# Local attention over 32 tokens: v as one 128x128 product, arranged by head parity in twelve DMAs a unit

**Trace summary.** How to read it: one execution, slowest core, us unless ns; L and a number is a source line. 1 busy time by engine, 2 the same in 40 slices (tenths; PEclk the granted TensorE clock), 3 DMA queues, 4 the chain that set the end, 5 groups by cost and what they waited for, 6 DMA issues and landing times. The chain is left out here.

```text
span 5461.5 us, 198836 instructions
## 1 busy us (share of the span) xinstructions
PE 4916.6 (90%) x79698; PEld 3224.2 (59%) x79698; DVE 3683.0 (67%) x5907; ACT 3530.5 (65%) x7836; POOL 2977.3 (55%) x3701
## 2 busy tenths in 40 slices
PE   3888879998999989998999899998999878798998
PEld 1333357774777557774777567764777534575675
DVE  2777758873887467864888378755877344793883
ACT  3566658873888558873888378864887333673673
POOL 0000058871888368863888188844887000781880
PEclk7899989998999999999999999999999988999998
DMA  2100021110111111111111011110111100110111
GB/s 88 37 26 25 8 67 39 40 38 25 38 39 39 31 31 39 39 31 31 40 39 40 27 34 40 39 39 23 39 39 38 38 1 27 38 35 19 31 35 39
DMA packets 166650, 192.40 MB, mean 35 GB/s; under 512 B 49711, under 2 KB 119244, under 8 KB 164172
## 3 DMA queue, kind: packets, MB, share of 16 engines
q1 hardware_dynamic: 165708, 179.41, 12.2%
HBM read 44.87 MB, written 8.39 MB: 10 GB/s over the span
## 5 line engine op out<-in xcount | busy, mean ns | idle before, releaser
L795 POOL TENSOR_TENSOR arena<-arena 128x1024 f32<-128x1024 f32 x384 | 904.8, 2356 | 17.6 <-DVE arena L729 5.3
L548 PE MATMUL psum<-arena 128*128 128x512 f32 x1536 | 768.5, 624 | 115.5 <-DVE arena L729 55.9
L801 POOL TENSOR_TENSOR arena<-arena,att_rinv 128x1024 f32<-128x1024 f32 x384 | 730.5, 1902 | 56.8 <-POOL arena L795 2.6
L713 ACT ACTIVATE arena<-psum 64x256 f32<-64x256 f32 x1536 | 581.2, 378 | 263.8 <-PE psum L626 248.7
L439 POOL TENSOR_TENSOR arena<-arena,att_scale_qk 128x352 f32<-128x352 f32 x80 | 71.1, 928 | 1228.6 <-PEq L2128 598.9
L737 DVE TENSOR_REDUCE att_ssq<-arena 128x16 f32<-128x1024 f32 x384 | 464.4, 1209 | 138.6 <-ACT arena L659 138.6
L755 DVE TENSOR_REDUCE att_den<-arena 128x8 f32<-128x512 f32 x384 | 263.5, 686 | 432.9 <-ACT arena L690 432.9
L635 PEld LDWEIGHTS psum<-arena 128*128 128x128 f32 x3072 | 410.5, 196 | 190.1 <-issue 175.1
L729 DVE TENSOR_TENSOR arena<-psum,arena 128x512 f32<-128x512 f32 x768 | 490.9, 681 | 0.0
L342 PE MATMUL psum<-hn,ffn_w 128*114 (+3 forms) x972 | 452.5, 617 | 32.4 <-ACT L360 32.4
L548 PEld LDWEIGHTS psum<-arena 128*128 128x128 f32 x1536 | 269.4, 195 | 358.2 <-issue 290.5
(11 more groups left out here) (206 smaller groups left out, 10316.6 us busy)
## 6 DMA issues: line engine op xcount, KB each, us to landing
arena<-arena SPq DMA_DIRECT2D x768, 64.0 KB, 2.0
arena<-arena SPq DMA_DIRECT2D x1536, 32.0 KB, 1.9
arena<-arena SPq DMA_DIRECT2D x128, 128.0 KB, 2.3
arena<-parts SPq DMA_DIRECT2D x384, 32.0 KB
arena<-in_L_wqkv SPq DMA_DIRECT2D x7, 1536.0 KB, 7.2
xres<-xa SPq DMA_DIRECT2D x32, 256.0 KB, 2.3
parts<-arena SPq DMA_DIRECT2D x16, 384.0 KB, 2.9
arena<-in_L_wo SPq DMA_DIRECT2D x7, 512.0 KB, 7.2
```

Of the source, the lines that this page charges most:

```text
L548: mm = nc.tensor.matmul(ps[:, side, :], s.h[:, tile % NT, :], att.wqkv[:, at:at + GW], start=True, stop=True, skip_group_check=True)
L713: ins = nc.scalar.activation(dst, src, ACT.Copy)
L795: nc.gpsimd.tensor_tensor(flat(s.qkr[:, n % 2, :, :]), flat(s.cos[:, :, :]), flat(s.sin[:, :, :]), ALU.add).then_inc(s.s_rotated, 1)
L801: nc.gpsimd.tensor_tensor(qk, qk, s.rinv[:, :].unsqueeze(2).to_broadcast([P, 2 * GH, HD]), ALU.mult).then_inc(s.s_normalised, 1)
```

**Timings so far.**

- median of 3 runs: 5461.04 us
- the profiled execution, its own time: 5463.28 us
- span of the profile: 5461.5 us
- TensorE products busy: 4916.6 us (90%)
- TensorE weight loads busy: 3224.2 us (59%)
- VectorE busy: 3683.0 us (67%)
- ScalarE busy: 3530.5 us (65%)
- GpSimd busy: 2977.3 us (55%)
- mean granted TensorE clock: 0.947 of full speed
- dynamic DMA queue: 165,708 packets, 179.41 MB, 12.2% of 16 engines

**Computes.**

```python
def attn_layer(x, Wqkv, qs, ksc, Wo):
    b, n, _ = x.shape
    qkv = x @ Wqkv
    q, k, v = jnp.split(qkv, 3, -1)
    q, k, v = (sh(q), sh(k), sh(v))          # (b, heads, n, 64)
    q = l2norm(q) * qs
    k = l2norm(k) * ksc
    ...                                      # rotary position on q and k
    out = local_attention(q, k, v)
    out = out.transpose(0, 2, 1, 3).reshape(b, n, INNER)
    return out @ Wo

def local_attention(q, k, v):
    bq, bk, bv = ...                         # (b, heads, n // 32, 32, 64)
    bk2, bv2 = (look(bk), look(bv))          # the window before, then the own one: 64 keys
    ...
    sim = jnp.einsum('bhwie,bhwje->bhwij', bq, bk2) * QK_SCALE
    sim = jnp.where(mask, -jnp.finfo(sim.dtype).max, sim)
    attn = jax.nn.softmax(sim, -1)
    out = jnp.einsum('bhwij,bhwje->bhwie', attn, bv2)
    return out.reshape(b, h, n, d)
```

**Patch.** The v product of a unit becomes one product of all 128 tokens with 512 columns. ScalarE copies it to a new buffer `vn`, which holds tokens by partition, with a ring of four. Twelve DMAs a unit, where there were six, then build both arrangements from `vn`: four make `vt` (64 partitions each) and eight make `vs` (32 partitions each). `vt` shrinks from four buffers to three, `vs` grows from two to three, and the DMAs of a unit wait for the weighted values three units back, not two. Space for it comes out of `kt`, of whose 3 x 1024 columns 2 x 1024 remain reserved in this block.

```diff
-        self.kt, top = m.carve(top, [P, 3 * 1024])
-        self.vt, top = m.carve(top, [P, self.U, 2, 4, HD])
-        self.vs, top = m.carve(top, [P, 2, 2, 4, HD])
+        self.kt, _ = m.carve(top, [P, 3 * 1024])
+        top += 2 * 1024
+        self.vn, top = m.carve(top, [P, self.U, 2, 4, HD])
+        self.vt, top = m.carve(top, [P, 3, 2, 4, HD])
+        self.vs, top = m.carve(top, [P, 3, 2, 4, HD])
...
-        self.s_v_shifted = [sem(f"band_v_shifted{i}") for i in range(2)]
+        self.s_v_shifted = [sem(f"band_v_shifted{i}") for i in range(3)]
...
-        SHIFTS = 16 * 6
+        SHIFTS = 16 * 12
...
-                eng.wait_ge(s.s_v_shifted[n % 2], SHIFTS * (n // 2 + 1))
+                eng.wait_ge(s.s_v_shifted[n % 3], SHIFTS * (n // 3 + 1))
...
             done(pe, s.s_v_copied, n - 1)
-            for b in range(2):
-                for p in range(2):
-                    at = (2 * G + g) * GW + p * GW // 2
-                    mm = nc.tensor.matmul(ps[HD * p:HD * (p + 1), 2, b * GW // 2:(b + 1) * GW // 2], s.h[:, tile % NT, HD * b:HD * (b + 1)],
-                                          att.wqkv[:, at:at + GW // 2], start=True, stop=True, skip_group_check=True)
-            mm.then_inc(s.s_v_projected, 1)
+            at = (2 * G + g) * GW
+            nc.tensor.matmul(p_v, s.h[:, tile % NT, :], att.wqkv[:, at:at + GW], start=True, stop=True,
+                             skip_group_check=True).then_inc(s.s_v_projected, 1)
 
         def pe_values(pe, n):
-            done(pe, s.s_v_copied, n)
-
             shifted(pe, n)
...
-                        v = s.vt[rows, n % U, b // 2, c, :] if b % 2 else s.vs[rows, n % 2, b // 2, c, :]
+                        v = (s.vt if b % 2 else s.vs)[rows, n % 3, b // 2, c, :]
...
-            done(act, s.s_values_weighted, n - U)
             shifted(act, n - G)
-            nc.scalar.activation(s.vt[:, n % U, :, :, :].rearrange("p b c d -> p (b c d)"), p_v, ACT.Copy).then_inc(s.s_v_copied, 1)
+            nc.scalar.activation(s.vn[:, n % U, :, :, :].rearrange("p b c d -> p (b c d)"), p_v, ACT.Copy).then_inc(s.s_v_copied, 1)
...
-            done(sp, s.s_values_weighted, n - 2)
+            done(sp, s.s_values_weighted, n - 3)
             for p in range(2):
-                first, second = slice(HD * p, HD * p + 32), slice(HD * p + 32, HD * (p + 1))
-                sp.dma_start(s.vs[first, k % 2, :, :, :], s.vt[first, k, :, :, :]).then_inc(s.s_v_shifted[k % 2], 16)
-                sp.dma_start(s.vs[second, k % 2, 1, :, :], s.vt[second, k, 0, :, :]).then_inc(s.s_v_shifted[k % 2], 16)
-                sp.dma_start(s.vs[second, k % 2, 0, :, :], s.vt[second, before, 1, :, :]).then_inc(s.s_v_shifted[k % 2], 16)
+                half, first, second = (slice(HD * p + lo, HD * p + hi) for lo, hi in ((0, HD), (0, 32), (32, HD)))
+                signal = s.s_v_shifted[n % 3]
+                for b in range(2):
+                    sp.dma_start(s.vt[half, n % 3, b, :, :], s.vn[HD * b:HD * (b + 1), k, p, :, :]).then_inc(signal, 16)
+                    sp.dma_start(s.vs[first, n % 3, b, :, :], s.vn[HD * b:HD * b + 32, k, p, :, :]).then_inc(signal, 16)
+                sp.dma_start(s.vs[second, n % 3, 1, :, :], s.vn[32:HD, k, p, :, :]).then_inc(signal, 16)
+                sp.dma_start(s.vs[second, n % 3, 0, :, :], s.vn[P - 32:P, before, p, :, :]).then_inc(signal, 16)
...
-                        nc.vector.memset(band.kt[:, :], 0.0)
-                        nc.vector.memset(band.vt[:, :, :, :, :], 0.0)
+                        nc.vector.memset(band.kt[:, 0:2 * 1024], 0.0)
+                        nc.vector.memset(band.vn[:, :, :, :, :], 0.0)
```

More of the change, by code:

```diff
@@ L832, in _ @@
                     sp_shift(sp, n)
-                shifted(sp, UNITS - 2)
-                shifted(sp, UNITS - 1)
+                for n in range(UNITS - 3, UNITS):
+                    shifted(sp, n)
             @block.tensor
```

**Estimate beforehand.** SyncE's queue was taken to bound the kernel: a layer costs 64 x 8.03 - 9 = 505 us instead of 470, six layers 210 us more, 5461 + 210 = 5671 us. Range 5510 to 5790.

**After the run.** The kernel now needs 8.7% more time.

The changed kernel took 5935.64 us (median of four runs, 5931.19 to 5938.67), the kernel before on the same terms 5458.76 us: a ratio of 1.0875, 95% interval 1.0857 to 1.0894, or 477 us more. The direction was forecast, the size was not: 5670 us had been expected, 5790 us at most.

A forecast was written before the change was run, and what follows sets the result against it.

The forecast's parts named there:

- SyncE's queue becomes the limit, since twelve issues don't fit into a unit.: In the six local-attention layers, twelve issues need 7.62 us a unit, more than TensorE's 7.34 us, so SyncE's queue limits.
- The single product saves TensorE 0.1 us a unit, 38 us in all, if nothing rises above it.: On TensorE, one 512-column product (0.98 us) replaces four v products (1.08 us together), saving 38 us over 384 units.
- Longer issues add some 0.4 us to twelve of 0.635 us, so a unit takes 8.03 us.: On SyncE's queue, long issues like one of 1.12 us add some 0.4 us per twelve, giving about 8.0 us a unit.
- Some 9 us a layer stay hidden because the queue may fall behind.: Values come 19 us after their v, issuing and landing take 10, so the ring of three hides some 9 us a layer.
- The issues might last less than 0.6 us, so that twelve fit.: Strongest rival: twelve new issues fit into 7.2 us, TensorE stays the limit, 5423 us; chance of faster 0.06.

**Why the prediction had the direction right and the size wrong.**

The main cause, shown by runs: SyncE issues the DMAs of a unit one after another at about 0.72 us each, and twelve of them need 8.64 us where the kernel before, at TensorE's pace, took 7.36 us a unit. With its six DMAs cut into twelve, and bytes, buffers and products unchanged, the kernel before took 5927 us, against 5936 us of the changed kernel; cut into ten, it took 5481 us, and uncut 5456 us.

- *SyncE's queue becomes the limit, since twelve issues don't fit into a unit.* Right. The queue's 1172 us of waits for the weighted values vanished, and from the start of a layer to its end the issues follow each other with no pause longer than 0.5 us.
- *The single product saves TensorE 0.1 us a unit, 38 us in all, if nothing rises above it.* The size came out, in part by luck, and it is worth nothing here. With only eight of the twelve DMAs issued the kernel took 5418 us, 38 us under the kernel before; with all twelve TensorE waits anyway. But the forecast took 1.08 - 0.98 us from the durations of rows, and the row of the single product lasts 1.13 us. From start to start the product saves 0.05 to 0.06 us, and the transposes behind it, which the forecast did not name, save as much.
- *Longer issues add some 0.4 us to twelve of 0.635 us, so a unit takes 8.03 us.* This is the step that failed. The twelve issues alone, 7.62 us, were right (a median of 0.59 us and 0.04 us to the next, after as before); the addition for the long ones was not. A burst of six with one issue of 1.12 us had been read, 0.53 us more than usual, which doubled is 1.06 us; it was then cut to 0.4 us with no row behind the cut. Summed over all issues of the block, the time above 0.59 us in those that last longer than 0.7 us is 184 us before (0.48 us per six) and 376 us after (0.98 us per twelve). With twice the 0.48 us the sum is 7.62 + 0.96 = 8.58 us, near the 8.64 us measured, and it could be had from the trace before. The miss is 0.61 us a unit, 234 us over 384 units.
- *Some 9 us a layer stay hidden because the queue may fall behind.* Mis-sized too. From the end of a layer's last issue to the first product of the phase behind it, 11.6 us passed before and 8.8 us after, on average over the six layers: 2.8 us are hidden, 6.2 us a layer less than forecast, 37 us in all. Why it is no more was not tested. The two misses are 271 us together; the pace before was 7.36 us a unit and not 7.34, which takes 8 us off, and the forecast sum of 5671 us lies 265 us under the measured 5936 us. From the first product of a layer to that of the phase behind it the layers took 498.6 us before and 577.8 us after; six times the difference is 475 of the 477 us.
- *The issues might last less than 0.6 us, so that twelve fit.* This way to a faster kernel did not come: the median issue of the block is 0.59 us before and after, and two halves cut out of one DMA, 16 partitions each, take 1.22 us together.

The row of waits that grew most, 805 us of ScalarE's copy of v for the DMAs, shows the limit's effect and not a second cause. With one more buffer for v the row vanished, 421 us of the same waiting turned up in front of TensorE's weighted values, and the kernel took 5940 us.

From one issue to the next SyncE takes 0.72 us on average, and a DMA of the block lands 1.9 to 2.0 us after its issue began (medians, kernel before). The landings overlap while the issues don't, so twelve issues set the time of the block. The Trainium skill says, in DMA: Bandwidth & Descriptors, section "Issuing engines are not separate DMA queues", that issuing from several engines at once only saves the sequencer's time to initiate a DMA, which is usually small beside the DMA itself. On that size this trace disagrees: 0.72 us are over a third of 2.0 us. What a second issuing engine would give back here was not run.

**What to carry to other kernels.**

Count the DMAs that one queue issues in one period of a pipeline, multiply by the mean time from one issue to the next (with the long ones among them, over many periods and not from one burst), and compare with the period. Here eight issues (5.8 us of 7.36) cost nothing that was seen, ten (7.2 us) cost 24 us of 5456, and twelve (8.64 us) became the period. Where a wait has grown, ask which resource has no pause left before adding a buffer; here the buffer only moved the wait. Few large DMAs beat many small ones here not by bytes, since halved DMAs cost the same to issue: with its DMAs cut in half and equal bytes the kernel before was 471 us slower. The Trainium skill, in DMA: Bandwidth & Descriptors, section "Rules for kernel authors", advises joining many small transfers into one large one, and that run agrees.

**What the runs showed of the hardware.**

In this block an issue on SyncE's queue had one price over all sizes tried: a median of 0.59 us for 16, 32 or 64 partitions and for 16, 32 or 64 KB, with some 0.04 us to the next, and 0.51 to 0.54 us where the queue had waited for something just before. It isn't the price of every issue: elsewhere in the changed kernel 384 loads of 32 KB from a DRAM tensor (`parts`) have a median of 0.30 us, on the same queue. What makes the difference was not tested. In this block about one issue in nine is longer than 0.75 us (267 of 2304 before, 503 of 4608 after), up to 2.0 and 2.3 us. What makes these long ones was not found; their share, 11.6% and 10.9%, stays nearly the same with twice the issues and 100 MB more.

TensorE's granted clock went with the place of the waits, at no price that shows in the time. With five buffers for v, where the changed kernel has four and where the gaps of a step stand together in front of the weighted values, the mean clock of the four runs was 0.921 to 0.928, against 0.942 to 0.946 in the changed kernel; the times were 5932.60 to 5949.03 and 5931.19 to 5938.67 us. In the middle of a layer it was 0.97 against 0.99. At the end of one, where TensorE was busy for 9.63 of 18 us, it ran at 0.50, the lower of its two levels. The views, first with five buffers (stretch, length, busy time of PE, PEld, DVE, ACT and POOL, granted clock, DMA share, GB/s), then the changed kernel:

```profile
1973.00:1991.00 18.00, 9.63 (x151) 8.15 (x150) 1.64 (x5) 3.78 (x10) 1.04 (x1) 0.50 0.14 36
1500.00:1900.00 400.00, 346.17 (x7481) 248.50 (x7477) 275.15 (x418) 278.99 (x649) 292.48 (x370) 0.97 0.26 64
```

```profile
1500.00:1900.00 400.00, 358.29 (x7503) 242.24 (x7504) 272.28 (x420) 269.83 (x655) 294.25 (x375) 0.99 0.26 64
```
